# LSTM steps whose rounded state half is written by the gate product, with the products of the difference moved to the end

### What is the reference?

```python
def step(carry, x_t):
    h, c = carry
    g = x_t @ Wih.T + h @ Whh.T + bias
    i, f, gg, o = jnp.split(g, 4, axis=-1)
    c = jax.nn.sigmoid(f) * c + jax.nn.sigmoid(i) * jnp.tanh(gg)
    h = jax.nn.sigmoid(o) * jnp.tanh(c)
    return ((h, c), None)
...
for p in range(1, MAX_SKIP + 1):
    nw = Tv // p
    wins = h[:, :nw * p, :].reshape(Bv * nw, p, Hd)
    last = _lstm_last(Wih[p - 1], Whh[p - 1], bih[p - 1], bhh[p - 1], wins)
    idx = jnp.arange(nw) * p + (p - 1)
    h = h.at[:, idx, :].set(last.reshape(Bv, nw, Hd))
```

### What was edited?

VectorE forms the rounded half by writing the product of gate and tanh(cell) straight into the hi tile, then forms the full state by the same product, then the difference. TensorE's `step` waits for hi, runs the two matmuls with the hi half for every gate, waits for the split to be done, and runs the matmul with the lo half for every gate; the recurrent part has the same two passes. A gate is reported done after its matmul of the last pass. The last step (k = 10) still forms only the full state.

```diff
-                dve.tensor_tensor(h, gate[:, OUT, 0:n], cell_tanh[:, 0:n], ALU.mult).then_inc(h_ready, 1)
-                if k == NS - 1:
-                    return
-                dve.wait_ge(h_ready, g.count(NS, k + 1))
+                if k == NS - 1:
+                    dve.tensor_tensor(h, gate[:, OUT, 0:n], cell_tanh[:, 0:n], ALU.mult).then_inc(h_ready, 1)
+                    return
                 if st.ends_windows:
-                    nth = NC + RESPLIT.index(k) + 1
-                    split(h, st.columns(state_hi), st.columns(state_lo), state_hi_set, g.count(NX, nth), state_split)
+                    hi, lo, hi_set, done = st.columns(state_hi), st.columns(state_lo), state_hi_set, state_split
+                    nth = g.count(NX, NC + RESPLIT.index(k) + 1)
                 else:
-                    split(h, rec_hi[:, 0:n], rec_lo[:, 0:n], rec_hi_set, g.count(NR, RECURRENT.index(k) + 1), rec_split)
+                    hi, lo, hi_set, done = rec_hi[:, 0:n], rec_lo[:, 0:n], rec_hi_set, rec_split
+                    nth = g.count(NR, RECURRENT.index(k) + 1)
+
+                dve.tensor_tensor(hi, gate[:, OUT, 0:n], cell_tanh[:, 0:n], ALU.mult).then_inc(hi_set, 1)
+                dve.tensor_tensor(h, gate[:, OUT, 0:n], cell_tanh[:, 0:n], ALU.mult).then_inc(h_ready, 1)
+                dve.wait_ge(hi_set, nth)
+                dve.wait_ge(h_ready, g.count(NS, k + 1))
+                dve.tensor_tensor(lo, h, hi.bitcast(F32), ALU.subtract).then_inc(done, 1)
...
             def step(g, k):
                 st = STEPS[k]
                 n = st.windows
-                wait_past(pe, state_split, g.count(NX, state_ready(k)))
+                wait_past(pe, state_hi_set, g.count(NX, state_ready(k)))
                 for q in st.gates:
...
                     at = slice(q * H, (q + 1) * H)
-                    last = product(gate_ps[q][:, 0:n], (wih_hi[:, st.p - 1, at], wih_lo[:, st.p - 1, at]),
-                                   (st.columns(state_hi), st.columns(state_lo)), last=st.zero_state)
+                    pe.matmul(gate_ps[q][:, 0:n], wih_hi[:, st.p - 1, at], st.columns(state_hi), start=True, stop=False)
+                    pe.matmul(gate_ps[q][:, 0:n], wih_lo[:, st.p - 1, at], st.columns(state_hi), start=False, stop=False)
+                wait_past(pe, state_split, g.count(NX, state_ready(k)))
+                for q in st.gates:
+                    at = slice(q * H, (q + 1) * H)
+                    last = pe.matmul(gate_ps[q][:, 0:n], wih_hi[:, st.p - 1, at], st.columns(state_lo), start=False,
+                                     stop=st.zero_state)
                     if st.zero_state:
                         last.then_inc(gate_done, 1)
                 if not st.zero_state:
+                    pe.wait_ge(rec_hi_set, g.count(NR, RECURRENT.index(k - 1) + 1))
+                    for q in st.gates:
+                        at = slice(q * H, (q + 1) * H)
+                        pe.matmul(gate_ps[q][:, 0:n], whh_hi[:, st.p - 2, at], rec_hi[:, 0:n], start=False, stop=False)
+                        pe.matmul(gate_ps[q][:, 0:n], whh_lo[:, st.p - 2, at], rec_hi[:, 0:n], start=False, stop=False)
                     pe.wait_ge(rec_split, g.count(NR, RECURRENT.index(k - 1) + 1))
                     for q in st.gates:
                         at = slice(q * H, (q + 1) * H)
-                        product(gate_ps[q][:, 0:n], (whh_hi[:, st.p - 2, at], whh_lo[:, st.p - 2, at]),
-                                (rec_hi[:, 0:n], rec_lo[:, 0:n]), first=False).then_inc(gate_done, 1)
+                        pe.matmul(gate_ps[q][:, 0:n], whh_hi[:, st.p - 2, at], rec_lo[:, 0:n], start=False,
+                                  stop=True).then_inc(gate_done, 1)
```

More of the change, by code:

```diff
@@ L673, in states @@
                 h = st.columns(state) if st.ends_windows else rec[:, 0:n]
+                if k == NS - 1:
+                    dve.tensor_tensor(h, gate[:, OUT, 0:n], cell_tanh[:, 0:n], ALU.mult).then_inc(h_ready, 1)
+                    return
+                if st.ends_windows:
+                    hi, lo, hi_set, done = st.columns(state_hi), st.columns(state_lo), state_hi_set, state_split
+                    nth = g.count(NX, NC + RESPLIT.index(k) + 1)
+                else:
+                    hi, lo, hi_set, done = rec_hi[:, 0:n], rec_lo[:, 0:n], rec_hi_set, rec_split
+                    nth = g.count(NR, RECURRENT.index(k) + 1)
+                dve.tensor_tensor(hi, gate[:, OUT, 0:n], cell_tanh[:, 0:n], ALU.mult).then_inc(hi_set, 1)
                 dve.tensor_tensor(h, gate[:, OUT, 0:n], cell_tanh[:, 0:n], ALU.mult).then_inc(h_ready, 1)
-                if k == NS - 1:
-                    return
+                dve.wait_ge(hi_set, nth)
                 dve.wait_ge(h_ready, g.count(NS, k + 1))
-                if st.ends_windows:
-                    nth = NC + RESPLIT.index(k) + 1
-                    split(h, st.columns(state_hi), st.columns(state_lo), state_hi_set, g.count(NX, nth), state_split)
-                else:
-                    split(h, rec_hi[:, 0:n], rec_lo[:, 0:n], rec_hi_set, g.count(NR, RECURRENT.index(k) + 1), rec_split)
+                dve.tensor_tensor(lo, h, hi.bitcast(F32), ALU.subtract).then_inc(done, 1)
             def first_split(g):
```

### What did one profiled run look like?

The page is one execution under the profiler, slowest core; times in us unless marked ns, Lnnn a source line. Parts: engine busy times, 40 slices in busy tenths (PEclk is TensorE's granted clock), DMA queues, the critical chain, the costliest instruction groups (busy, mean ns, idle before and its releaser), DMA issues.

```text
span 799.8 us, 10448 instructions
## 1 busy us (share of the span) xinstructions
PE 769.5 (96%) x3460; PEld 596.3 (75%) x3460; DVE 506.6 (63%) x1128; ACT 307.3 (38%) x555; POOL 78.0 (10%) x65
## 2 busy tenths in 40 slices
PE   7989999999999999999999999999999999999885
PEld 6766787678867886788768886788778876787434
DVE  6865466656557565755665675756665366658785
ACT  5243335333423451352523352244333343422735
POOL 1210020102002200202011200202020001001000
PEclk9999999999999999999999999999999999999997
DMA  8800000000000100000000100010000000000507
GB/s 321 221 2 0 1 1 0 1 1 0 1 1 1 53 1 1 1 27 27 0 0 0 52 0 0 0 52 0 1 1 1 0 1 1 0 1 1 210 0 211
DMA packets 25557, 23.90 MB, mean 30 GB/s; under 512 B 2224, under 2 KB 19504, under 8 KB 25520
## 3 DMA queue, kind: packets, MB, share of 16 engines
q1 hardware_dynamic: 23360, 22.81, 8.8%
q10 hardware_dynamic: 2160, 0.61, 0.4%
HBM read 15.03 MB, written 8.39 MB: 29 GB/s over the span
## 4 chain that ended last, share of the span: by engine, by line
PE 83%; DVE 7%; issue 5%; ACT 2%; POOL 1%; DMA 1%; POOLq 0%; DVEq 0%; SPq 0%; ACTq 0%
PE bank L894 16%; PE bank L895 15%; PE bank L896 15%; PE bank L962 10%; PE bank L957 10%; PE bank L958 10%; PE bank L922 3%; PE bank L950 3%; PE bank L980 1%; ACT gate L459 1%; DVE state_lo L574 1%; DVE state L674 1%; DVE adj_lo L600 1%; ACT cell_tanh L462 1%; DMA xa<-x_dram 1%
## 5 line engine op out<-in xcount | busy, mean ns | idle before, releaser
L459 ACT ACTIVATE gate<-bank,bias 128x256 f32<-128x256 f32 (+2 forms) x312 | 165.0, 566 | 357.0 <-PE bank L896 356.5
L894 PE MATMUL bank<-state_hi,wih_hi 128*128 128x256 f32 (+2 forms) x312 | 149.9, 481 | 3.7 <-DVE state_lo L574 2.7
L895 PE MATMUL bank<-state_lo,wih_hi 128*128 128x256 f32 (+2 forms) x312 | 147.7, 474 | 0.0
L896 PE MATMUL bank<-state_hi,wih_lo 128*128 128x256 f32 (+2 forms) x312 | 147.5, 473 | 0.0
L660 DVE TENSOR_TENSOR cand<-gate 128x256 f32<-128x256 f32 (+2 forms) x48 | 24.0, 500 | 155.7 <-ACT gate L459 155.7
L957 PE MATMUL bank<-adj_hi,y_hi 128*128 128x512 f32 x256 | 101.9, 398 | 1.1 <-DVE y_hi L572 1.1
L958 PE MATMUL bank<-adj_lo,y_hi 128*128 128x512 f32 x256 | 101.3, 396 | 0.0
L894 PEld LDWEIGHTS bank<-state_hi,wih_hi 128*128 128x128 f32 x312 | 62.7, 201 | 32.0 <-issue 11.0
L896 PEld LDWEIGHTS bank<-state_hi,wih_lo 128*128 128x128 f32 x312 | 64.0, 205 | 27.1 <-issue 13.4
L895 PEld LDWEIGHTS bank<-state_lo,wih_hi 128*128 128x128 f32 x312 | 62.7, 201 | 22.2 <-issue 10.3
L462 ACT ACTIVATE cell_tanh<-cell 128x512 f32<-128x512 f32 (+2 forms) x88 | 45.2, 514 | 59.1 <-DVE cell L665 41.4
(11 more groups left out here) (156 smaller groups left out, 1173.3 us busy)
## 6 DMA issues: line engine op xcount, KB each, us to landing
hidden_scratch<-hb SPq DMA_DIRECT2D x16, 256.0 KB, 2.1
hidden<-hidden_scratch SPq DMA_DIRECT2D x4, 1024.0 KB, 8.9
out_dram<-xa SPq DMA_DIRECT2D x16, 256.0 KB, 3.1
xa<-adj_t_dram SPq DMA_DIRECT2D x7, 512.0 KB, 8.7
xa<-x_dram SPq DMA_DIRECT2D x7, 512.0 KB, 7.1
xa<-x_dram SPq DMA_DIRECT2D x2, 256.0 KB, 3.8
h<-adj_t_dram SPq DMA_DIRECT2D x1, 512.0 KB, 10.5
whh_first_stage<-whh_t_dram SPq DMA_DIRECT2D x2, 256.0 KB, 11.1
```

The source lines that it names most:

```text
L459: act.activation(gate[:, q, 0:n], gate_ps[q][:, 0:n], ACT.Tanh if q == CELL else ACT.Sigmoid, bias=bias[:, (st.p - 1) * GATES + q:(st.p - ...
L894: pe.matmul(bank, a_hi, b_hi, start=first, stop=False)
L895: pe.matmul(bank, a_hi, b_lo, start=False, stop=False)
L896: return pe.matmul(bank, a_lo, b_hi, start=False, stop=last)
```

### What were the times without the change?

| | |
|---|---|
| time, median of three (lowest to highest) | 801.79 us (801.09 to 802.66) |
| profiled execution: its span (no own device time is listed beside the three) | 799.8 us |
| TensorE matmul busy | 769.5 us, 96% |
| VectorE busy | 506.6 us, 63% |
| ScalarE busy | 307.3 us, 38% |
| L459, the gates on ScalarE | x312, mean 566 ns |
| L894 to L896, input products | x312 each, mean 481, 474, 473 ns |
| L894 to L896, recurrent products | x192 each, mean 319, 313, 313 ns |
| L674, the state at the end of windows, on VectorE | x40, median 692 ns |
| TensorE matmul waits for state_lo (L574) | 2.7 us in 5 waits, longest 1.0 |
| weight load waits for state_lo (L574) | 7.0 us in 10 waits, longest 1.8 |

### What was predicted before the run?

TensorE was taken to set the time, busy 87.94 of 88.00 us per period. 0.7 us at the end, about 0.1 in each of seven periods, little at hand-overs: plus 1 us, perhaps 3; forecast 802.7 us, range 800.6 to 805.5.

### Did it help?

New time over old: 1.0092, so slower.

The changed kernel takes 808.65 us (median; 808.15 to 809.29), the kernel before 801.72 us beside it: a ratio of 1.0092, 95% interval 1.0078 to 1.0106. It is slower by 6.9 us.

What follows compares the result with a forecast made beforehand.

Steps and rivals of the forecast that it cites:

- the hand-overs from one step to the next gain little: Between successive LSTM steps: each exposed hand-over gains between about 0.2 us and minus 0.2 us.
- the earlier rounded half: Start of the next LSTM step: its first product skips the copy and difference, taking about 1.2 us off the chain.
- the later gates: First gate of a step finishes later: 1.4 us in a recurrent step, 0.9 us in a first one, at 512 columns.
- TensorE's stall of 1.01 us: TensorE's wait after the steps of p = 1: claimed to stay nearly as it is.
- the last state comes 0.7 us later: End of the program, 256 columns: state 6 x 0.12 = 0.7 us later, where TensorE already waited 0.44 us; 0.7 in the sum.
- about 0.1 in each of seven periods: Term of the sum for the periods: about 0.1 us added in each of seven.
- some tenths before the transposes of the state: Steady periods: the later state may put some tenths of a us before its transposes.

### Why the size was wrong, and the sign right in part by luck

The main cause of the loss of 6.9 us (808.65 for 801.72): in each of the five steady periods (about 88 us, one graph each) TensorE stands still twice, for 0.69 and 0.72 us, until work of other graphs is done. One is VectorE's scaling of an aggregate, the other ScalarE's copy of transposed features out of a PSUM bank. Both are queued behind gates of the LSTM that are now finished later: with the products of the difference last, the first gate of a recurrent step is finished six products later, and ScalarE and VectorE take their programs in order. With the recurrent products of just the two steps ahead of this work (k = 3 and k = 5, the second steps of p = 2 and p = 3) put back gate by gate, the kernel took 799.74 us instead of 808.65 us. With the gates left late and only these two pieces of work moved forward in their queues it took 801.58 us, the time of the kernel before.

**Right: the hand-overs from one step to the next gain little.** The prediction set the earlier rounded half (1.2 us) against the later gates (0.9 to 1.4 us) and said that TensorE's stall of 1.01 us after the steps of p = 1, where it waits for the split state, would stay nearly as it is. It measured 0.86 us. Two sizes on the way were off. Where the columns lie two apart, at p = 2, the input products start every 0.45 us and not every 0.23 us, so in the first step of p = 2 the first gate came 1.80 us later, not 0.9 us. And ScalarE, taking the gates back to back, does win something back: the last gate of that step ended only 0.25 us later. In the second step of p = 2 the first gate came 1.41 us later and the last ended 1.04 us later.

**Right: the last state comes 0.7 us later.** TensorE's wait for it went from 0.44 to 1.15 us. As a term of the time it did not show: from the last period's first transpose to the end the program took 151.4 us for 151.3 us. Up to the transposes of the last state it is 0.3 us longer (70.5 for 70.2 us) and behind them 0.3 us shorter, which stays unexplained.

**Wrong: "about 0.1 in each of seven periods".** This is the term that failed: a steady period grew by 1.27 us (89.36 for 88.09 us), and the five of them hold 6.4 of the 7.0 us of span. The prediction looked for new waits only along the LSTM's own chain, at the hand-over to the next step and at the transposes of the state; at these transposes no wait appeared in the steady part. But everything behind the late gates in the queues is later too. Counted from the start of step 3, the scaling of the aggregate ended after 17.68 us in the kernel before (332.19 - 314.51) and after 19.06 us in the changed one (335.32 - 316.26), 1.38 us more. That this is nearly the 1.4 us of six products is chance: with TensorE's new order alone it was 1.19 us more, with VectorE's new products alone 0.21 us more. The copy started 0.83 us later, counted from the start of step 5 (8.28 for 7.45 us).

The room was readable in the trace before: 0.75 us at the scaling and 0.30 us at the copy of the transposed features. TensorE started 0.06 and 0.14 us after the end of what it waited for, so 1.38 - 0.75 + 0.06 = 0.69 us and 0.83 - 0.30 + 0.14 = 0.67 us of stall are to be expected. Measured, with the listed wait and the part that a matmul's shown length hides (0.39 us shown, 0.23 us to the next start): 0.53 + 0.16 = 0.69 and 0.56 + 0.16 = 0.72 us, 1.41 us per period. A hand-over, at the start of step 7, gains about 0.2 us against it.

**Luck in the sign.** The forecast was 1 us more, with a time within 0.2% as the likeliest outcome. Its sum had 0.7 us at the end, which did not lengthen the program, and some tenths before the transposes of the state, where no wait came. The kernel is slower for a reason that the sum does not hold.

**What the change is worth without these waits.** With the two steps put back gate by gate, and also with the queues reordered, the period is 87.85 us, 0.24 us under the 88.09 us of the kernel before. One place shows it: the distance from the last matmul ahead of step 7 to its first one was 0.44 us (354.94 to 355.38), and is 0.22 us (354.87 to 355.09) with the two steps gate by gate. So the forecast that the hand-overs as a whole gain next to nothing was a little too low.

**Neither half of the change pays alone.** The hi half from the gate product in the old order took 803.04 us, 1.9 us more than the kernel before, as TensorE then meets the longer split; the new order with the old split took 813.98 us.

### What carries over to other kernels?

When a change makes one result late, list everything that stands behind it in the queues of the engines that use it, and set the delay against the room of each, above all of what gives a buffer back to a saturated engine; an engine's waits before the change do not show where it has only 0.3 us to spare. Putting the independent instruction that the engine waits for ahead of the late one was enough here to get back to the time before. Read also which instruction a wait for a buffer names: here TensorE waited for VectorE's scaling, though the bank had been read 2.3 us earlier. Measure stalls of a pipelined engine by the distance of starts, or by an instruction that recurs once per period, since the listed waits told only 1.1 of 1.4 us.

### What was not expected of the hardware?

As a measure of lost time the listed wait of a matmul is too short by 0.16 us each time, since the one before it is shown as 0.39 us long while the next would start after 0.23 us. The Trainium skill, "Perfetto Trace Analysis", section "Tensor Engine Instruction (MATMUL, LD_WEIGHTS)", says that the profiler estimates TensorE's end times from the size of the instruction and an SBUF delay. No run here shows where a matmul really ends; the starts are what the stalls above are taken from.

VectorE's multiplication of the aggregate took 2.29 us while GpSimd ran its subtraction, and 0.69 us where it was moved ahead of it. In that run the slow one was the product that then met GpSimd, with 1.77 us where its like takes 0.52 us. Timeline of that run:

```profile
330.70 0.69 DVE L755 TENSOR_TENSOR unsplit<-unsplit,dinv_row 128x512 f32<-128x512 f32 x1
...
335.28 1.90 POOL L318 TENSOR_TENSOR norm<-xa,moments 128x1024 f32<-128x1024 f32 x1
...
335.79 1.77 DVE L665 TENSOR_TENSOR rec_hi<-gate,cell_tanh 128x342 fp32r<-128x342 f32 x1 [0.56 <-ACT cell_tanh L442]
```

All of these have two inputs in SBUF. By the Trainium skill, "SBUF — State Buffer", section "Who interferes with whom", such a VectorE instruction contends with a GpSimd instruction that reads SBUF; the trace agrees. So about 1.6 of the 2.29 us ahead of one of the two stalls were this contention, which was there before the change too (2.20 us).

The granted clock of TensorE fell to 0.72 of full speed, a mean of its two levels (1.2 and 2.4 GHz), from 136 to 141 us in the kernel before, right behind the stall of 1.01 us; after the stall of 0.86 us at the same place in the changed kernel it stayed at 1.00. With VectorE's part alone the stall there was 1.44 us, and the clock was 0.93 from 136 to 141 us and 0.72 from 141 to 146 us. With TensorE's order alone it was 1.09 us, and the clock stayed at 1.00 up to 146 us and was 0.91 from there to 160 us. These are single profiled executions.
